# A two-layer decoder: early tile clears in cross attention, another reciprocal in the recurrence, a mixture tail in six pieces

### What is the reference?

```python
x = _layernorm(x + _L0_attn_ref(x, ...))          # stage A
x = _layernorm(x + _L0_xattn_ref(x, ctx, ...))    # stage B, 16 heads of 8 features
x = _layernorm(x + _L0_ffn_ref(x, ...))           # stage C
x = _layernorm(x + _L1_attn_ref(x, ...))          # stage D
x = _layernorm(x + _L1_xattn_ref(16, 128, 256, w, u, x, ctx))  # stage E, the recurrence
x = _layernorm(x + _L1_ffn_ref(x, ...))           # stage F, 16 experts, 4 of them for each token

# the recurrence, one step
no = jnp.maximum(o, u + kt)
A = jnp.exp(o - no)
E = jnp.exp(u + kt - no)
y = (A * p + E * vt) / (A * q + E)

def _layernorm(x, axis=-1, eps=1e-05):
    m = jnp.mean(x, axis=axis, keepdims=True)
    v = jnp.var(x, axis=axis, keepdims=True)
    return (x - m) / jnp.sqrt(v + eps)
```

### What was edited?

Cross attention: the four pairs of QS and KS are all cleared ahead of the rounds instead of one ahead and three within round 0, and KS is filled as 32-bit words that hold two bf16 ones. Recurrence: 1/den is made as exp(-ln(den)) by ScalarE and refined by one Newton step in two VectorE operations, one round later than before; the sign that the step leaves is taken up by a subtraction at the end. Mixture: the accumulators are read back in six pieces, of 2, 2, 4, 4, 2 and 2 rows; GpSimd adds two of them; sums, moments, norm and store of the output go piece by piece, and the block of its own for the store is gone.

```diff
+    PAIR_OF_ONES = float(np.array([0x3F803F80], np.uint32).view(np.float32)[0])
...
-                    if isinstance(r, int) and r == 0 and g in (0, 5, 10):
-                        clear(g // 5 + 1)
...
                 nc.vector.memset(QS[n][:].rearrange("p h s -> p (h s)").bitcast(F32), 0.0)
-                nc.vector.memset(KS[n][:], 1.0).then_inc(cleared[n], 1)
-
-            clear(0)
+                nc.vector.memset(KS[n][:].rearrange("p h s -> p (h s)").bitcast(F32), PAIR_OF_ONES).then_inc(cleared[n], 1)
+
+            for n in range(R):
+                clear(n)
...
+    num = [room.sb(f"num{j}", [P, BG, P]) for j in range(2)]
+    den1 = room.sb("part", [P, BG, P])
+    den = [room.sb(f"den{j}", [P, BG, P]) for j in range(2)]
+    logd = room.sb("logd", [P, BG, P])
+    guess = [room.sb(f"guess{j}", [P, BG, P]) for j in range(2)]
+    off = room.sb("off", [P, BG, P])
     inv = room.sb("inv", [P, BG, P])
...
-        for r in range(-1, U + 2):
+        for r in range(-1, U + 3):
...
-                    reached(pool, inv_ready, r - 1)
-                    nc.gpsimd.tensor_tensor(den[:], den1[:], ex[i][:, NEW, :, 1:], ALU.add).then_inc(den_ready, 1)
+                    reached(pool, off_ready, r - 2)
+                    nc.gpsimd.tensor_tensor(den[i][:], den1[:], ex[i][:, NEW, :, 1:], ALU.add).then_inc(den_ready, 1)
...
+                if exists(r - 1):
+                    i = 1 - c
+                    act.wait_ge(den_ready, r)
+                    nc.scalar.activation(logd[:], den[i][:], ACT.Ln).then_inc(log_ready, 1)
+                    act.wait_ge(log_ready, r)
+                    reached(act, inv_ready, r - 2)
+                    nc.scalar.activation(guess[i][:], logd[:], ACT.Exp, scale=-1.0).then_inc(guess_ready, 1)
...
-                if exists(r - 2):
-                    pe.wait_ge(y_ready, r - 1)
-                    reached(pe, added, r - 3)
+                if exists(r - 3):
+                    i = 1 - c
+                    pe.wait_ge(y_ready, r - 2)
+                    reached(pe, added, r - 4)
                     for n in range(BG):
-                        m = nc.tensor.transpose(y_ps[c][:, n], y[c][:, n], ident[:])
+                        m = nc.tensor.transpose(y_ps[i][:, n], y[i][:, n], ident[:])
...
+                if exists(r - 2):
+                    dve.wait_ge(guess_ready, r - 1)
+                    nc.vector.tensor_tensor(off[:], den[c][:], guess[c][:], ALU.mult).then_inc(off_ready, 1)
+                    dve.wait_ge(off_ready, r - 1)
+                    nc.vector.scalar_tensor_tensor(inv[:], off[:], 2.0, guess[c][:], ALU.subtract,
+                                                   ALU.mult).then_inc(inv_ready, 1)
+                    dve.wait_ge(inv_ready, r - 1)
+                    reached(dve, y_turned, r - 3)
+                    nc.vector.tensor_tensor(y[c][:], num[c][:], inv[:], ALU.mult).then_inc(y_ready, 1)
...
-                    nc.vector.tensor_tensor(num[:], old[:], enter[:], ALU.add).then_inc(num_ready, 1)
-                    dve.wait_ge(den_ready, r)
-                    nc.vector.reciprocal(inv[:], den[:]).then_inc(inv_ready, 1)
-                    dve.wait_ge(inv_ready, r)
-                    reached(dve, y_turned, r - 2)
-                    nc.vector.tensor_tensor(y[i][:], num[:], inv[:], ALU.mult).then_inc(y_ready, 1)
-                if exists(r - 2):
-                    dve.wait_ge(y_turned, r - 1)
-                    nc.vector.tensor_tensor(part(X, g - 1, c), part(X, g - 1, c), y_ps[c][:], ALU.add).then_inc(added, 1)
+                    nc.vector.tensor_tensor(num[i][:], old[:], enter[:], ALU.add).then_inc(num_ready, 1)
+                if exists(r - 3):
+                    at = part(X, (r - 3) // KC, i)
+                    dve.wait_ge(y_turned, r - 2)
+                    nc.vector.tensor_tensor(at, at, y_ps[i][:], ALU.subtract).then_inc(added, 1)
...
-    x_back = [room.sem(f"x_back{n}") for n in range(4)]
-    Q = B // 4
+    ENDS = [(0, 2), (2, 4), (4, 8), (8, 12), (12, 14), (14, 16)]
+    BY_POOL = (2, 3)
+    x_back = [room.sem(f"x_back{n}") for n in range(len(ENDS))]
+    stored = room.sem("stored")
+
+    def columns(n):
+        return slice(ENDS[n][0] * D, ENDS[n][1] * D)
+
+    def by_vector(n):
+        lo, hi = ENDS[n]
+        return range(lo, lo + 1), range(lo + 1, hi)
...
-            for n in range(4):
+            for n, (lo, hi) in enumerate(ENDS):
                 for k, to in enumerate((X[:], second)):
-                    sp.dma_start(to[:, n * Q * D:(n + 1) * Q * D].rearrange("p (b d) -> p b d", b=Q),
-                                 acc[k][n * Q * P:(n + 1) * Q * P].rearrange("(b p) d -> p b d", b=Q)).then_inc(
-                                     x_back[n], 16)
-            for n in range(4):
+                    sp.dma_start(to[:, columns(n)].rearrange("p (b d) -> p b d", b=hi - lo),
+                                 acc[k][lo * P:hi * P].rearrange("(b p) d -> p b d", b=hi - lo)).then_inc(x_back[n], 16)
+            for n, (lo, hi) in enumerate(ENDS):
                 sp.wait_ge(x_back[n], 32)
+                sp.wait_ge(dve_normed, n + 1)
+                sp.wait_ge(act_normed, n + 1)
+                sp.dma_start(A["out"][lo:hi].rearrange("b t d -> t b d"),
+                             X[:, columns(n)].rearrange("p (b d) -> p b d", b=hi - lo)).then_inc(stored, 16)
+            sp.wait_ge(stored, 16 * len(ENDS))
...
+            for n in BY_POOL:
+                pool.wait_ge(x_back[n], 32)
+                nc.gpsimd.tensor_tensor(X[:, columns(n)], X[:, columns(n)], second[:, columns(n)],
+                                        ALU.add).then_inc(pool_summed, 1)
...
-            norm.scalar_part(act)
+            for n in range(len(ENDS) + 1):
+                if n < len(ENDS):
+                    lo, hi = ENDS[n]
+                    act.wait_ge(norm.stats_ready, hi)
+                    nc.scalar.activation(norm.root[:, lo:hi], norm.stats[:, lo:hi, 1], ACT.Sqrt,
+                                         bias=eps[:]).then_inc(norm.root_ready, 1)
+                if n >= 1:
+                    act.wait_ge(norm.offset_ready, n)
+                    for b in by_vector(n - 1)[1]:
+                        row = X[:, b * D:(b + 1) * D]
+                        last = nc.scalar.activation(row, row, ACT.Identity, scale=norm.rstd[:, b:b + 1],
+                                                    bias=norm.offset[:, b:b + 1])
+                    last.then_inc(act_normed, 1)
...
-            for b in range(B):
-                if b % Q == 0:
-                    dve.wait_ge(x_back[b // Q], 32)
-                rows_ = X[:, b * D:(b + 1) * D]
-                nc.vector.tensor_tensor(rows_, rows_, second[:, b * D:(b + 1) * D], ALU.add).then_inc(x_summed, 1)
-                if b >= 1:
-                    dve.wait_ge(x_summed, b)
-                    norm.moments_of(dve, b - 1)
-            dve.wait_ge(x_summed, B)
-            norm.moments_of(dve, B - 1)
-            norm.vector_part(dve)
+            for n in range(len(ENDS) + 1):
+                if n < len(ENDS):
+                    lo, hi = ENDS[n]
+                    if n in BY_POOL:
+                        dve.wait_ge(pool_summed, BY_POOL.index(n) + 1)
+                    else:
+                        dve.wait_ge(x_back[n], 32)
+                        nc.vector.tensor_tensor(X[:, columns(n)], X[:, columns(n)], second[:, columns(n)],
+                                                ALU.add).then_inc(x_summed, 1)
+                        dve.wait_ge(x_summed, n + 1 - sum(k < n for k in BY_POOL))
+                    for b in range(lo, hi):
+                        norm.moments_of(dve, b)
+                    dve.wait_ge(norm.moments_ready, hi)
+                    for b in range(lo, hi):
+                        nc.vector.bn_aggr(norm.stats[:, b], norm.all_moments[:, b]).then_inc(norm.stats_ready, 1)
+                if n >= 1:
+                    lo, hi = ENDS[n - 1]
+                    dve.wait_ge(norm.root_ready, n)
+                    nc.vector.reciprocal(norm.rstd[:, lo:hi], norm.root[:, lo:hi]).then_inc(norm.rstd_ready, 1)
+                    dve.wait_ge(norm.rstd_ready, n)
+                    nc.vector.scalar_tensor_tensor(norm.offset[:, lo:hi], norm.stats[:, lo:hi, 0], -1.0,
+                                                   norm.rstd[:, lo:hi], ALU.mult, ALU.mult).then_inc(norm.offset_ready, 1)
+                    for b in by_vector(n - 1)[0]:
+                        row = X[:, b * D:(b + 1) * D]
+                        last = nc.vector.tensor_scalar(row, row, norm.stats[:, b, 0:1], norm.rstd[:, b:b + 1],
+                                                       ALU.subtract, ALU.mult)
+                    last.then_inc(dve_normed, 1)
...
-        with nc.Block() as block:
-
-            @block.sync
-            def _(sp):
-                sp.dma_start(out.rearrange("b t d -> t b d"), X[:].rearrange("p (b d) -> p b d", b=B)).then_inc(stored, 16)
```

(16 more changed lines are left out.)

### Where does the old version spend its time?

One profiled execution on the slowest core, in us unless ns is written; L12 is line 12 of the kernel. 1 busy time (PEld: TensorE's weight loads), 2 busy tenths in 40 slices (PEclk: granted clock), 3 DMA queues, 4 the chain that ended last, 5 costly groups with the idle time before them and its releaser, 6 DMA issues. The chain is left out here.

```text
span 1802.4 us, 29777 instructions
## 1 busy us (share of the span) xinstructions
PE 1436.6 (80%) x9234; PEld 1126.2 (62%) x9234; DVE 1131.8 (63%) x2794; ACT 930.9 (52%) x2281; POOL 769.2 (43%) x636
## 2 busy tenths in 40 slices
PE   6789999999997279999877999978611288998881
PEld 5677888888886045555456766666510277787870
DVE  4556566665665577777537333465699676777774
ACT  4666666666665147777654233414344354444441
POOL 3545656656654121111000366522245105777771
PEclk9999999999999579999968899987855558999996
DMA  3111000000000332322141388631000437999995
GB/s 129 47 59 36 1 1 1 1 1 1 1 1 24 75 111 73 81 65 75 26 157 45 107 231 224 163 100 48 1 0 0 150 105 211 239 251 236 229 224 155
DMA packets 90894, 166.18 MB, mean 92 GB/s; under 512 B 11568, under 2 KB 64576, under 8 KB 88448
## 3 DMA queue, kind: packets, MB, share of 16 engines
q1 hardware_dynamic: 67664, 132.48, 24.0%
q0 software_dynamic: 22656, 31.76, 9.4%
q10 hardware_dynamic: 432, 0.20, 0.0%
HBM read 125.64 MB, written 38.23 MB: 91 GB/s over the span
## 5 line engine op out<-in xcount | busy, mean ns | idle before, releaser
L298 POOL TENSOR_TENSOR all_ctx<-all_ctx,A_sin 128x512 f32<-128x512 f32 x128 | 165.4, 1292 | 231.5 <-ACT all_ctx L328 231.5
L836 DVE TENSOR_REDUCE B_negmax<-bank 128x2 f32<-128x512 f32 x256 | 165.1, 687 | 54.4 <-PE bank L758 51.5
L685 ACT ACTIVATE B_pr<-bank 128x512 f32<-128x512 f32 x256 | 147.7, 602 | 63.9 <-PE bank L749 61.7
L327 ACT COPY all_ctx<-bank 64x512 f32<-64x512 f32 x128 | 74.8, 584 | 179.5 <-DVE A_qT L491 176.5
L2220 PE MATMUL bank<-F_t,F_w 128*128 128x128 f32 x1264 | 156.2, 277 | 0.1
L2220 PEld LDWEIGHTS bank<-F_t,F_w 128*128 128x128 f32 x1264 | 149.6, 194 | 0.6 <-issue 0.5
L2057 POOL DMA_INDIRECT acc<-all_ctx,F_index x79 | 126.4, 1600 | 46.1 <-issue 16.6
L758 PE MATMUL bank<-B_KS,B_QS 128*128 128x256 bf16 x512 | 104.3, 290 | 36.1 <-DVE B_negmax L836 21.7
L2050 POOL DMA_INDIRECT all_ctx<-rows,F_index x79 | 77.9, 986 | 93.4 <-DVE F_index L2335 69.6
L181 PE MATMUL bank<-A_xT_hi,A_wqk_hi 128*128 128x512 f32 x256 | 107.5, 420 | 11.2 <-DVE A_wqk_lo L460 11.2
L2123 ACT ACTIVATE F_t<-F_t 128x128 f32<-128x128 f32 x158 | 48.9, 309 | 114.3 <-DVE F_t L2377 113.1
(11 more groups left out here) (401 smaller groups left out, 4210.9 us busy)
## 6 DMA issues: line engine op xcount, KB each, us to landing
F_w<-in_m_wb SPq DMA_DIRECT2D x79, 514.0 KB, 4.8
C_lines<-in_f_wb SPq DMA_DIRECT2D x18, 608.0 KB, 5.5
BC_up<-in_f_wb SPq DMA_DIRECT2D x14, 608.0 KB, 4.3
spread<-B_part SPq DMA_DIRECT2D x16, 384.0 KB, 2.8
c_acc<-C_zero SPq DMA_DIRECT2D x2, 2304.0 KB
BC_down<-in_f_wb SPq DMA_DIRECT2D x7, 608.0 KB, 5.4
all_ctx<-in_wqk SPq DMA_DIRECT2D x16, 256.0 KB, 3.2
F_w_all<-in_m_w SPq DMA_DIRECT2D x1, 4096.0 KB, 14.2
```

The source lines that it names most:

```text
L298: nc.gpsimd.tensor_tensor(to, to, sin[:, None, :].to_broadcast([P, BG, P]), ALU.mult).then_inc(turned[i], 1)
L685: nc.scalar.activation(pr[h % (2 * HB)][:], s_ps[h % 2][:], ACT.Exp).then_inc(p_ready, 1)
L836: nc.vector.tensor_reduce(negmax[:, :, g], m_ps[g % 2][:], AX.X, ALU.max, negate=True).then_inc(max_ready, 1)
```

### How fast was the old version?

| | before |
|---|---|
| median of 3 runs | 1811.43 us (1806.76 to 1812.37) |
| profiled execution, its time | 1804.16 us |
| profiled execution, span | 1802.4 us |
| TensorE (PE) busy | 1436.6 us, 80% |
| VectorE (DVE) busy | 1131.8 us, 63% |
| ScalarE (ACT) busy | 930.9 us, 52% |
| GpSimd (POOL) busy | 769.2 us, 43% |

### What was predicted before the run?

The prediction took the moved work to lie on the path in all three stages, with VectorE pacing cross attention's round 0 and never idle in a recurrence round; 17 + 14 + 9 = 40 us, from 1811.43 to about 1771 us, range 1760 to 1787 us.

### Faster or slower?

Faster: a run takes 1.3% less time than it did.

The changed kernel takes 1785.56 us (median of 4 runs, 1785.32 to 1785.92), the kernel before 1811.9 us beside it (4 runs, 1806.76 to 1816.55). The medians differ by 26.3 us. The ratio estimated from the runs is 0.9871, with a 95% interval of 0.9844 to 0.9898: 1.3% faster, 18 to 28 us. 1771 us had been forecast.

The account below looks back on a forecast made before the run.

Parts of the forecast that it names:

- all three of its terms: Savings forecast in the three changed stages: 17 us in cross attention, 14 us in the recurrence, 9 us in the tail.
- The recurrence: 14 us forecast: Recurrence: eight units save 15 us as VectorE's rounds shorten; a slightly longer drain leaves 14 us.
- a round of VectorE loses 1.9 us: Recurrence: a product of about 0.69 us and a two-operand step of about 0.75 us replace the 3.34 us reciprocal.
- strongest way to a slower end: Recurrence: table reloads delay the guess, adding 3 us to 8 rounds; DMAs give nothing back elsewhere; about 1820 us; slower 0.02.
- slightly longer drain: End of the recurrence: a longer drain lowers the forecast saving from 15 to 14 us.
- Cross attention: 17 us forecast: Cross attention: moving three pairs of clears out of round 0 frees up to 19 us; net 17 us saved.
- the size of that wait: Cross attention: round 2 was expected to wait about 2 us for its tiles, which must arrive earlier by DMA.
- The tail: 9 us forecast: Tail: in six pieces most of the store runs under the reads and the norm; 9 us saved.
- only about 3 us of work for the last piece stay behind the last read: Tail: about 3 us for the last piece were to remain behind the last read, before its store.
- the 3 to 4 us that the prediction gave the last piece's store: End of the tail: the last piece's store was to take 3 to 4 us.

### Why the forecast had the direction right and the size too large

The kernel became 1.3% faster mainly because of the clears of cross attention, which are shorter as 32-bit words and no longer stand in the first round: that stage fell from 334.4 to 322.7 us, 11.7 of the 21.1 us that the three changed stretches gave. With three of the four clears back in that round, but as 32-bit words, the stage took 327.5 us, so that the width of the word gave 6.9 us and the place another 4.8 us. The forecast of 40 us was too large in all three of its terms, the most in the recurrence.

*The recurrence: 14 us forecast, 4.4 us measured.* The step that failed is that a round of VectorE loses 1.9 us, the reciprocal's 3.34 us less two new operations of about 0.7 us. The three prices were about right: the new operations took 0.68 and 0.69 us. What was left out is what GpSimd did beside the reciprocal. Two of its products ran there and, in a steady round, cost VectorE nothing. With the reciprocal gone they run beside the scan for the maxima and the operation behind it (the first gap, which makes an argument of the exponentials). These grow from 1.22 to 1.60 us and from 0.75 to 1.49 us, and the round falls only from 12.64 to 11.82 us. It was shown by cutting the two products to a sliver: in the changed kernel the round then takes 10.70 us, within 0.1 us of the round that was forecast, and the stage gains 12.0 us; in the kernel before the round stays at 12.65 us. Of the 2 us that are then still missing, one is the end of the stage: from the last unit's scan for the maxima to the norm it took 30.6 us before, 32.6 us with the products cut and 33.7 us as changed, where 1 us more had been allowed. With the old recurrence put back alone, its stage took 126.4 us and the kernel 1789.42 us, where the forecast gain would have meant 1799 us or more.

The Trainium skill says on its page "SBUF — State Buffer", in the section "Who interferes with whom", that a VectorE instruction with at most one input in on-chip memory (SBUF), outside the modes that use two ports, does not contend with GpSimd, and in "SBUF: two separate sides" that one with two such inputs can, against a GpSimd instruction that reads SBUF. This case agrees: the reciprocal, with one input, stays at 3.34 us beside GpSimd, and the gap, with two, doubles to 1.49 us.

*The table reloads.* The prediction's strongest way to a slower end was ScalarE reloading its tables of functions twice a unit and the guess, exp(-ln(den)), arriving late at VectorE. The reloads came, the lateness did not: the trace has 16 loads of 1.283 us for the 8 units, but VectorE never waited for the guess in the steady rounds. Only in the last two rounds, with no next unit to work on, did it wait, 1.49 us each (up to 1378.81 and 1388.50 us). These waits are part of the 3.1 us by which the end of the stage grew; the forecast had a "slightly longer drain" of 1 us.

The Trainium skill, on its page "ScalarE: Activation LUTs", section "Table sets: the hidden batching unit", has a table set that holds both functions, so that a logarithm and an exponential take one load. This kernel did not get it: one load stood ahead of every logarithm and one ahead of every exponential behind it.

*Cross attention: 17 us forecast, 11.7 us measured.* The clears cost what was forecast, 1.76 us each as 32-bit words, and fitted into the idle time ahead of the first round. Up to the wait for round 2, which handles the third batch entry, the first rounds had become 21.7 us shorter (22.8 instead of 44.5 us from their first matmul), more than the 19 us forecast. The step that failed is the size of that wait, forecast as about 2 us: TensorE waited 10.06 us for the tiles. With the early rounds shorter, the store that feeds that round's tiles was issued while loads of later stages' weights were still going through the same DMA queues, and what follows it came 8.1 us later. With those loads issued later, that became 2.8 us, the wait 4.89 us and the stage 318.5 us, 15.9 us under the kernel before. About half of the wait was therefore the loads, the rest the tiles' own chain of issues and landings.

*The tail: 9 us forecast, 5.0 us measured.* The step that failed is that only about 3 us of work for the last piece stay behind the last read: it was 7.6 us. The read landed at about 1772.4 us, but VectorE was not done with the pieces before it and came to the last one at 1776.72 us. So the norm ends 23.5 us after the first read is issued, as before (23.4 us): from 1768.97 us, when 8 of 16 rows were added, VectorE's chain of moments, sums and small operations runs without a wait, and ScalarE ends it at 1779.95 us. With GpSimd's share of the sums moved to VectorE the norm ended 22.8 us after the first issue, within the 22.4 to 23.5 us of the five traces that left it with GpSimd, so the waits for GpSimd were not what set it. The gain is that of the store: 4.2 us behind the norm instead of 9.2 us, near the 3 to 4 us that the prediction gave the last piece's store.

*The rest.* The sum of the stretches is 21.1 us; the medians differ by 26.3 us, and the ratio's interval allows 18 to 28 us. The unchanged stretches differ by up to 5.5 us from one trace to another, and the traced execution of the kernel before, at 1804.16 us, was itself below its fastest timed run (1806.76 us), so that the difference between 21 and 26 can't be placed. The stage ahead of the recurrence took 73.7 to 74.0 us in four of the five kernels with the changed recurrence, and 75.6 to 75.8 us in the other four kernels. The clock that the chip granted to TensorE goes with it. From 20 to 22 us into that stage it was 1.00 (2.4 GHz) in the first four and 0.50 (1.2 GHz) in the others, which had full speed only from 24 us on, although TensorE had been busy for 9.6 of the 10 us ahead of that in either group. Why it rose sooner in the four is open.

### What carries over to other kernels?

Before a slow operation is replaced by fast ones, look at what the other engines do beside it: work that was hidden under it goes somewhere, and here it ended up beside operations that it slows, at 1.1 of the 1.9 us expected in a round. When a stretch is made shorter, ask what was in the DMA queues at the time at which the next tiles will now be stored and fetched. Before a tail is cut into pieces, see whether the engine that works through the pieces has time to spare; here it had none from the third piece on, and only the store was won.

### What did the runs show of the hardware?

- An addition of VectorE with one input in on-chip memory and one in the matmul's banks is not slowed by GpSimd: 0.68 us at 1353.01 us, with a product of GpSimd running from 1352.50 us, and as long in the kernel before at 1360.80 us, with GpSimd idle. An addition or product with both inputs in on-chip memory took 1.55 to 1.59 us beside GpSimd, and 0.68 to 0.69 us alone.
- GpSimd pays too: its second product took 1.17 us beside the reciprocal and 2.10 us beside the scan and the gap. Which of the two starts first seems to count: a scan with both inputs in on-chip memory that began 0.16 us ahead of a product of GpSimd (1360.51 and 1360.67 us) kept its 1.21 us.
- A clear's cost went by the element and not by the byte: 3.47 us for 4096 elements of 16 bits a partition, 1.76 us for 2048 of 32 bits, which are as many bytes.
- The same code took 294.3 to 299.8 us in the first mixture and 352.4 to 357.3 us in the second, over the eight traces.
